# Paired factors, V on ScalarE, and q/k halves made by GpSimd in the first attention of a two-layer kernel

**Profile.** One profiled execution on the slowest core, in us unless ns is written; L12 is line 12 of the kernel. 1 busy time (PEld: TensorE's weight loads), 2 busy tenths in 40 slices (PEclk: granted clock), 3 DMA queues, 4 the chain that ended last, 5 costly groups with the idle time before them and its releaser, 6 DMA issues. The chain is left out here.

```text
span 1075.8 us, 15040 instructions
## 1 busy us (share of the span) xinstructions
PE 778.1 (72%) x4848; PEld 358.2 (33%) x4848; DVE 808.7 (75%) x1474; ACT 690.8 (64%) x1427; POOL 215.3 (20%) x227
## 2 busy tenths in 40 slices
PE   5787787787766897123024489999987399989996
PEld 2333333333332333000012112222216267656765
DVE  3999999999994742875977578799915657766776
ACT  3888888888985465221002158788862199869985
POOL 0000000000000000193002512412000056546654
PEclk8699999999999898656556569999978599999999
DMA  6123222132211500520000310120000000000000
GB/s 190 59 84 93 59 89 88 60 111 66 72 46 45 148 0 1 182 74 0 0 1 0 100 38 31 40 70 1 2 1 0 1 2 3 11 12 4 2 12 11
DMA packets 37996, 48.62 MB, mean 45 GB/s; under 512 B 4917, under 2 KB 29749, under 8 KB 37881
## 3 DMA queue, kind: packets, MB, share of 16 engines
q1 hardware_dynamic: 37768, 47.46, 14.4%
q10 hardware_dynamic: 144, 0.13, 0.0%
HBM read 30.74 MB, written 17.83 MB: 45 GB/s over the span
## 5 line engine op out<-in xcount | busy, mean ns | idle before, releaser
L775 DVE TENSOR_REDUCE neg_max<-PS 128x2 f32<-128x1024 f32 x128 | 149.9, 1220 | 30.6 <-PE PS L636 30.0
L1571 POOL CAST o<-o 128x512 f16<-128x512 f32 x144 | 120.7, 838 | 214.1 <-ACT o L1562 211.5
L727 ACT ACTIVATE exp_ring<-PS 128x512 f32<-128x512 f32 x256 | 133.7, 606 | 43.4 <-PE PS L666 43.4
L384 DVE TENSOR_REDUCE neg_max<-PS 128x2 f32<-128x1024 f32 x128 | 155.8, 1218 | 7.3 <-PE PS L263 7.3
L1631 DVE TENSOR_TENSOR o<-o 128x512 f16<-128x512 f32 x144 | 102.1, 718 | 56.8 <-POOL o L1571 35.8
L281 PE MATMUL PS<-ident,exp_ring 128*128 128x128 f32 x512 | 83.1, 286 | 46.8 <-ACT turned L343 46.0
L1523 PE MATMUL PS<-w_high,o 128*128 128x128 f16 x576 | 104.0, 219 | 7.0 <-DVE o L1631 7.0
L333 ACT ACTIVATE exp_ring<-PS,neg_max 128x512 f32<-128x512 f32 x128 | 88.7, 693 | 31.4 <-DVE neg_max L384 31.0
L1526 PE MATMUL PS<-w_high,o 128*128 128x128 f16 x576 | 103.8, 219 | 0.0
L1525 PE MATMUL PS<-w_low,o 128*128 128x128 f16 x576 | 103.8, 219 | 0.0
L281 PEld LDWEIGHTS PS<-ident,exp_ring 128*128 128x128 f32 x512 | 57.2, 144 | 130.4 <-DVE exp_ring L416 66.8
(11 more groups left out here) (212 smaller groups left out, 1492.6 us busy)
## 6 DMA issues: line engine op xcount, KB each, us to landing
q_scratch<-qk_parts SPq DMA_DIRECT2D x60, 128.0 KB, 1.8
k_scratch<-qk_parts SPq DMA_DIRECT2D x60, 128.0 KB, 1.8
q_stack<-q_scratch SPq DMA_DIRECT2D x17, 384.0 KB, 3.8
k_stack<-k_scratch SPq DMA_DIRECT2D x17, 384.0 KB, 4.6
qk_parts<-in_piwT SPq DMA_DIRECT2D x1, 2048.0 KB
w_stage<-in_fcT SPq DMA_DIRECT2D x8, 256.0 KB, 10.2
w_stage<-in_prT SPq DMA_DIRECT2D x8, 256.0 KB, 2.8
q_stack<-q_scratch SPq DMA_DIRECT2D x3, 512.0 KB, 3.5
```

Of the source, the lines that this page charges most:

```text
L384: nc.vector.tensor_reduce(M.nm0[:, n % 4, :], PS[:, bank:bank + 2, :], AX.X, ALU.max, negate=True)\
L727: nc.scalar.activation(M.Pr[:, n % RING, :], PS[:, 4 + n % 3, :], ACT.Exp, scale=A.scale).then_inc(exp_done, 1)
L775: nc.vector.tensor_reduce(cols, PS[:, bank:bank + 2, :], AX.X, ALU.max, negate=True).then_inc(freed, 1)
L1571: nc.gpsimd.tensor_copy(M.hh[n % Q][:], M.sq[n % Q][:]).then_inc(hi_done, 1)
```

**Timings so far.**

| | before |
|---|---|
| time, median of 3 runs | 1083.55 us (1082.88 to 1084.37) |
| the profiled execution's own time | 1077.63 us |
| its span | 1075.8 us |
| granted TensorE clock, mean over the span | 0.87 |
| busy in the span: PE / DVE / ACT / POOL | 778.1 / 808.7 / 690.8 / 215.3 us |
| busy from 60 to 330 us: PE / DVE / ACT / POOL | 210.09 / 262.15 / 231.13 / 0.00 us |
| granted TensorE clock from 60 to 330 us | 1.00 |
| ScalarE's mean per tile: first and second exponential, copy of the transposed tile | 693, 690 and 603 ns |
| GpSimd's cast of 128 x 512 f32 to f16 in the last stage (line 1571) | 838 ns |

**Reference program.**

```python
q = (x @ Wq).reshape(B, T, 2 * H, D).transpose(0, 2, 1, 3) * scaling      # B=4, T=512, H=8, D=32
k, v = jnp.split(x @ Wkv, 2, axis=-1)                                     # k: 2H heads of 32, v: H heads of 64
attn_w = jax.nn.softmax(jnp.einsum('bhqd,bhkd->bhqk', q, k), axis=-1)
lam = jnp.exp(jnp.sum(lambda_q1 * lambda_k1)) - jnp.exp(jnp.sum(lambda_q2 * lambda_k2)) + LAMBDA_INIT
attn_w = attn_w.reshape(B, H, 2, T, T)
attn_w = attn_w[:, :, 0] - lam * attn_w[:, :, 1]
attn = jnp.einsum('bhqk,bhkd->bhqd', attn_w, v)                           # then rms norm, gamma, @ Wout
```

**Patch.** The reciprocal and the factor are done once for two neighbouring tiles. ScalarE copies V of every batch. ScalarE copies q and k to SBUF in f32, and GpSimd makes the high and the low half from that copy. Transposes run four tiles behind instead of three. Code for splitting joins and copies between engines, which was not in use, is taken out. Two tiles `raw0` of 128 x 2 x 512 f32 are added.

```diff
-    LEAD, TURN = 2, 3
+    LEAD, TURN = 2, 4
...
         @block.gpsimd
...
+            for g in range(G):
+                pool.wait_ge(raw_done, g + 1)
+                if g >= 2:
+
+                    pool.wait_ge(bounced[g % 2], 96 * (g // 2))
+                nc.gpsimd.tensor_copy(M.qk[:, g % 2, 0], M.raw0[g % 2][:]).then_inc(hi_done, 1)
+                pool.wait_ge(hi_done, g + 1)
+                nc.gpsimd.tensor_tensor(M.qk[:, g % 2, 1], M.raw0[g % 2][:], M.qk[:, g % 2, 0], ALU.subtract).then_inc(lo_done, 1)
...
                     elif last[0] == "qk":
-                        pe.wait_ge(lo_done, last[1] + 1)
+                        pe.wait_ge(raw_done, last[1] + 1)
...
         @block.scalar
         def _(act):
-            def high(use):
+            def take_qk(use):
                 g, bank = use[1], A.bank(use)
                 act.wait_ge(projected, A.count[use])
                 if g >= 2:
 
-                    act.wait_ge(bounced[g % 2], 96 * (g // 2))
-                nc.scalar.activation(M.qk[:, g % 2, 0], PS[:, bank:bank + 2, :], ACT.Copy, scale=scale).then_inc(hi_done, 1)
+                    act.wait_ge(lo_done, g - 1)
+                nc.scalar.activation(M.raw0[g % 2][:], PS[:, bank:bank + 2, :], ACT.Copy, scale=scale).then_inc(raw_done, 1)
...
+            def take_v(use):
+                b, half = use[1:]
+                act.wait_ge(projected, A.count[use])
+                if b >= 2:
+
+                    act.wait_ge(pv_done, 16 * (b - 1))
+                nc.scalar.activation(M.V0[b % 2][:, 2 * half:2 * half + 2, :], PS[:, A.bank(use):A.bank(use) + 2, :], ACT.Copy)\
+                  .then_inc(v_out, 1)
...
                 use = A.extra.get(n - 1)
-                if use is not None and use[0] == "qk":
-                    high(use)
+                if use is not None:
+                    if use[0] == "qk":
+                        take_qk(use)
+                    else:
+                        take_v(use)
...
             def ratio(n):
 
                 g, b, hp, j, qt = A.tile(n)
+                pair = slice(n % 8 - 1, n % 8 + 1)
                 dve.wait_ge(exp_done, n + 1)
-                nc.vector.reciprocal(M.s2[:, n % 8:n % 8 + 1], M.s2[:, n % 8:n % 8 + 1]).then_inc(inverse, 1)
-                dve.wait_ge(inverse, n + 1)
-                nc.vector.scalar_tensor_tensor(out=M.cc[:, n % 8:n % 8 + 1], in0=M.s1[:, b, qt, 32 * hp + j:32 * hp + j + 1],
-                                               scalar=M.nlam[:, 0:1], in1=M.s2[:, n % 8:n % 8 + 1],
+                nc.vector.reciprocal(M.s2[:, pair], M.s2[:, pair]).then_inc(inverse, 1)
+                dve.wait_ge(inverse, n // 2 + 1)
+                nc.vector.scalar_tensor_tensor(out=M.cc[:, pair], in0=M.s1[:, b, qt - 1:qt + 1, 32 * hp + j],
+                                               scalar=M.nlam[:, 0:1], in1=M.s2[:, pair],
                                                op0=ALU.mult, op1=ALU.mult).then_inc(factor, 1)
...
-            for n in range(N + A.TURN + 1):
-                m = n - A.TURN
-                if 0 <= m < N and not A.on_act(m):
-                    take(m)
-                if n < N:
+            for n in range(N + 1):
+                if n < N and n % 2:
                     ratio(n)
-                    if A.on_dve(n):
-                        join(n)
+                if n:
+                    join(n - 1)
                 if n + A.LEAD < N:
                     maxima(n + A.LEAD)
-                use = A.extra.get(n - 1)
-                if use is not None:
-                    if use[0] == "qk":
-                        low(use)
-                    else:
-                        take_v(use)
...
+            M.raw0 = [sb0(f"raw0{i}", [P, 2, S]) for i in range(2)]
```

More of the change, by code:

```diff
@@ L109, in output @@
         return k // 8 if k >= 0 and k % 8 == 0 and k // 8 < self.G else None
[L111 to L123, removed]
 def attention0(nc, M):
@@ L143, in attention0 @@
         projected = sem("projected")
+        raw_done = sem("raw_done")
         hi_done = sem("hi_done")
@@ L146, in attention0 @@
         v_out = sem("v_out")
-        v_first = sem("v_first")
         bounced = [sem(f"bounced{i}") for i in range(2)]
@@ L155, in attention0 @@
         factor = sem("factor")
-        scaled = sem("scaled")
-        joined_pool = sem("joined_pool")
-        joined_dve = sem("joined_dve")
+        joined = sem("joined")
         turned = sem("turned")
-        taken_act = sem("taken_act")
-        taken_dve = sem("taken_dve")
+        taken = sem("taken")
         pv_done = sem("pv_done")
@@ L211, in _ @@
             nc.gpsimd.memset(M.s1[:], 1.0).then_inc(s_set, 1)
-            for n in range(N):
-                if A.on_dve(n):
[L214 to L220, removed]
+            for g in range(G):
[5 more added lines that the diff above has]
+                nc.gpsimd.tensor_tensor(M.qk[:, g % 2, 1], M.raw0[g % 2][:], M.qk[:, g % 2, 0], ALU.subtract).then_inc(lo_done, 1)
         @block.tensor
@@ L229, in slot @@
                     elif last[0] == "qk":
-                        pe.wait_ge(lo_done, last[1] + 1)
-                    elif last[1] == 0:
-                        pe.wait_ge(v_first, last[2] + 1)
+                        pe.wait_ge(raw_done, last[1] + 1)
                     else:
-                        pe.wait_ge(v_out, 2 * (last[1] - 1) + last[2] + 1)
+                        pe.wait_ge(v_out, 2 * last[1] + last[2] + 1)
                 return A.bank(use)
@@ L265, in scores @@
                 mm.then_inc(scored, 1)
-            def taken(n):
-                if A.on_act(n):
-                    pe.wait_ge(taken_act, n + 1)
-                else:
-                    pe.wait_ge(taken_dve, n // 2 + 1)
             def turn(n):
[L274 to L277, removed]
+                pe.wait_ge(joined, n + 1)
                 if n:
-                    taken(n - 1)
+                    pe.wait_ge(taken, n)
                 for kt in range(4):
@@ L286, in product @@
                 if kt == 0:
-                    taken(8 * g + 7)
+                    pe.wait_ge(taken, 8 * g + 8)
                     if g:
                         pe.wait_ge(o_out, g)
[L291 to L294, removed]
+                    if hp == 0:
+                        pe.wait_ge(v_out, 2 * b + 2)
                 for j in range(2):
@@ L343, in take @@
                 nc.scalar.activation(turned_tile(n), PS[:, 6, :].rearrange("p (k q) -> p k q", q=P), ACT.Copy)\
-                  .then_inc(taken_act, 1)
+                  .then_inc(taken, 1)
+            def take_v(use):
[5 more added lines that the diff above has]
+                  .then_inc(v_out, 1)
             act.dma_start(M.Wqk[:, 0:1], M.Wqk_dram[:, 0:1]).then_inc(w_first, 16)
@@ L348, in _ @@
                 if use[0] == "qk":
-                    high(use)
+                    take_qk(use)
                 else:
-                    act.wait_ge(projected, A.count[use])
-                    nc.scalar.activation(M.V0[0][:, 2 * use[2]:2 * use[2] + 2, :], PS[:, A.bank(use):A.bank(use) + 2, :],
-                                         ACT.Copy).then_inc(v_first, 1)
+                    take_v(use)
             act.wait_ge(own, 2)
@@ L359, in _ @@
                 m = n - A.TURN
-                if 0 <= m < N and A.on_act(m):
+                if 0 <= m < N:
                     take(m)
                 use = A.extra.get(n - 1)
-                if use is not None and use[0] == "qk":
-                    high(use)
+                if use is not None:
+                    if use[0] == "qk":
+                        take_qk(use)
+                    else:
+                        take_v(use)
                 g = A.output(n)
@@ L372, in _ @@
         def _(dve):
[L373 to L379, removed]
             def maxima(n):
@@ L389, in ratio @@
                 g, b, hp, j, qt = A.tile(n)
+                pair = slice(n % 8 - 1, n % 8 + 1)
                 dve.wait_ge(exp_done, n + 1)
-                nc.vector.reciprocal(M.s2[:, n % 8:n % 8 + 1], M.s2[:, n % 8:n % 8 + 1]).then_inc(inverse, 1)
-                dve.wait_ge(inverse, n + 1)
-                nc.vector.scalar_tensor_tensor(out=M.cc[:, n % 8:n % 8 + 1], in0=M.s1[:, b, qt, 32 * hp + j:32 * hp + j + 1],
-                                               scalar=M.nlam[:, 0:1], in1=M.s2[:, n % 8:n % 8 + 1],
+                nc.vector.reciprocal(M.s2[:, pair], M.s2[:, pair]).then_inc(inverse, 1)
+                dve.wait_ge(inverse, n // 2 + 1)
+                nc.vector.scalar_tensor_tensor(out=M.cc[:, pair], in0=M.s1[:, b, qt - 1:qt + 1, 32 * hp + j],
+                                               scalar=M.nlam[:, 0:1], in1=M.s2[:, pair],
                                                op0=ALU.mult, op1=ALU.mult).then_inc(factor, 1)
[L397 to L411, removed]
             def join(n):
-                dve.wait_ge(factor, n + 1)
+                dve.wait_ge(factor, n // 2 + 1)
```

(4 more changed lines are left out.)

**After the run.** Slower: a run takes 1.9% more time than it did.

The changed kernel takes 1105.28 us (median of 4 runs, 1098.33 to 1106.04) where the kernel before takes 1083.22 us. The ratio is 1.0188, with a 95% interval of 1.0146 to 1.0230: it is slower.

What follows compares the result with a forecast made beforehand. VectorE was taken to pace the first attention, ScalarE close behind. Sixteen groups at 17.3 instead of 19.3 us save 32 us, less 2 to 4 at the start and about 1.5 at the end: net 27, so 1056.5 us, range 1046 to 1067.

Steps and rivals of the forecast that it cites:

- one more turn at the end: End of the first attention: the fourth outstanding turn of transposes costs about 1.5 us.
- about 1 us a group: First attention: added for a pair's wait for its second exponential and both ScalarE copies falling into one iteration.
- 17.3 us a group: First attention: a group of eight tiles takes 17.3 us instead of 19.3; sixteen groups give 32 us.
- VectorE's saving: First attention: sharing reciprocal and factor takes 1.8 us from a group, low half and V copies another 1.2 and about 0.45.
- VectorE alone set the pace: First attention: VectorE's starts follow without a gap, 2.25 us a tile, with ScalarE close behind after the change.
- The start: Start of the first attention: GpSimd making both halves before the first bounce costs 2 to 4 us.
- GpSimd was not hidden: First attention, later groups: the prediction claimed GpSimd's time is hidden, its halves being made a dozen tiles ahead.
- The way to the other side: First attention: new GpSimd and ScalarE work stalls VectorE, each pair over 4.9 us, about 1088 us; slower given 0.05.

**Why the prediction was wrong.**

**The main cause.** The change moved the transposes from three tiles behind the exponentials to four, and the prediction counted this as one more turn at the end, 1.5 us. It did see that the q/k copy and the output copy now fall into one iteration of ScalarE, and put about 1 us a group on this and on the wait for a pair's second exponential: 17.3 us a group. It did not see that a product and a projection would stand ahead of the next transposes on TensorE, and it had no term for TensorE's waits. These steps failed: a group took 21.2 us. With three tiles behind and all the rest of the change kept, the kernel took 1061.84 us instead of 1105.28, 43 us less, and 20 us less than the kernel before (ratio 0.9804). The kernel before with nothing but four tiles behind took 1098.81 us, 14 us more than itself with three; so at four tiles the rest of the change gained nothing.

The distance is also the phase of the schedule: products and output copies are counted from the transposes, projections from the group. At four, TensorE has a product and a projection ahead of the next transposes, and ScalarE has the output copy and the q/k copy ahead of the next exponential, the very one that the next scores need. From 60 to 330 us ScalarE waited 46.1 us for transposes (7.6 with three) and TensorE 33.4 us for exponentials (15.6 with three). TensorE's idles before these scores, 1.5 to 2.0 us long, went along with several us at a granted clock of 0.50, all fifteen of them from 97 us on; there four transposes took 1.09 us instead of 0.63.

**What shows the way, and what stays open.** With the projections moved behind the next transposes, at four tiles, the kernel took 1090.53 us. With ScalarE's copies of the projections moved one iteration later as well, it took 1087.12 us; but in that order one factor of VectorE in each group ran beside GpSimd's subtraction and took 1.75 us instead of 0.22. With the q and k halves made by ScalarE and VectorE again as well, as before the change, it took 1069.08 us, 14 us faster than before, still at four tiles; so most of the harm is the meeting of the pieces and not the distance. It is still 7 us slower than the kernel with three tiles, and why is open: TensorE waited 15.2 us for VectorE's low half, and no run at three tiles made the halves in this way. Five tiles gave 1088.51 us, with another meeting, read from its trace and not tested alone: ScalarE's wait for a product at each group's start fell into the iteration of the q/k copy. How the 43 us divide between the waits and the clock was not settled, as no run changed the clock alone. A hint within the changed kernel: its first two groups with V took 20.7 and 21.2 us while the clock was 1.00, and later ones 25.3 and 23.9 us, in stretches where it was about 0.82. With three tiles the first two took 19.1 us each at the same clock of 1.00, so there the waits alone cost 1.6 and 2.1 us.

**VectorE's saving was right.** Forecast were 1.81 us a tile with shared reciprocal and factor, plus 0.44 per pair, 4.06 us a pair; 4.18 us were measured. That VectorE alone set the pace was true of the kernel before only. Afterwards it stood idle 43.7 us between 60 and 330 us, waiting for scores.

**The group's 17.3 us were too few, with three tiles too.** With three tiles behind and all else as changed, 13 groups took 18.3 us on average, 17.65 without V and 19.1 with V: V on ScalarE made a group 1.5 us longer, where its copy takes 1.02 (with VectorE copying V, in the kernel before, 1.1 longer by the starts of its low halves). ScalarE was then the busier of the two, 197.8 us of the 220 from 100 to 320 us against VectorE's 193.4. At four tiles, with V copied by VectorE again, the kernel took 1095.32 us, 10 less.

**The start cost less than forecast.** First scores began 1.5 us later (21.29 against 19.77), where 2 to 4 were forecast, and by ScalarE's third q/k copy (36.53 against 36.48) nothing of it was left. GpSimd's cast of 1024 columns took only 1.04 us, its subtraction 2.1 to 2.5.

**GpSimd was not hidden, as the prediction had it, but was not the main cause.** One join per group was stretched beside its cast, from 0.75 to 1.21 us. With the halves made as before the change, at four tiles, the kernel took 1100.70 us, within the spread of the changed kernel.

**The way to the other side was named half.** The prediction allowed that new work on GpSimd and ScalarE stalls VectorE in every pair, for 1088 us. Work on ScalarE did stall it, but in the iterations around projections, and through the order rather than through the amount.

**What to carry to other kernels.**

A constant that sets how far one stage runs behind another is also a phase: before changing it, list for each engine what falls into the same iteration at the new value, and above all what then stands ahead of the operation that releases a shared buffer. When the pacing engine's work is cut, the next limit may be a loop of two engines that wait for each other, which no busy share shows; the list of waits does. And try the parts of a change one by one: here the parts meant to save time saved 20 us, and one number cost 43.

**What the runs showed of the hardware.**

VectorE and GpSimd hold each other up, depending on the operands. Timeline of the kernel after:

```profile
185.23 1.04 POOL L200 CAST qk_parts<-raw 128x1024 f16<-128x1024 f32 x1 [20.34 <-ACT raw L290]
...
185.60 1.21 DVE L372 SCALAR_TENSOR_TENSOR exp_ring<-exp_ring,cc 128x512 f32<-128x512 f32 x1
```

The join, with two SBUF inputs, ends at 186.81, 0.54 us after the cast (186.27), as if it had waited for it. Where the order put the factor (two SBUF inputs, 128 x 2) beside GpSimd's subtraction, it took 1.75 us and not 0.22, and ended with it; a reciprocal (one SBUF input) beside the same subtraction took 0.17 us as ever, and a maximum over PSUM beside such a subtraction (at 187.69 us in the kernel after) 1.22 us. The other way round, GpSimd's subtraction took 2.45 us where it started while the stretched join still ran (186.35 us), and 2.13 us otherwise. The Trainium skill, page "SBUF — State Buffer", section "SBUF: two separate sides", says that a VectorE operation with two SBUF inputs and a GpSimd operation that reads SBUF share a port pair, which whoever starts first keeps for the whole instruction. The traces agree: 1.53 us lost on an operation of 0.22.

TensorE's granted clock went from 1.00 to 0.50 with idles of 1.5 to 2.0 us, and came back after some us of work. The Trainium skill, page "TensorE: Matmul & The Clock Gate", Part 1, says that the clock is gated to half when the engine has been idle and that activity releases it; the trace agrees in that, with 1.00 at 97 us, 0.50 at 100 and 1.00 at 104 us. But the length of an idle did not decide by itself. In the kernel before, idles of up to 1.7 us left the clock at 1.00, and in the kernel after an idle of 2.0 us at 75 to 77 us did. With the projections moved behind the next transposes, TensorE had twelve idles of 2.07 us from 60 to 330 us: six went along with a fall (0.50 from 118.5 to 121.5 us), six did not (1.00 from 78.5 to 81.5 us).
